# Attention in three stages of a hybrid layer kernel: probabilities turned per key block for four heads, two heads stacked in the output product, unsplit queries and keys turned, rotation moved to GpSimd

**Profile.** How to read it: one execution, slowest core, us unless ns; L and a number is a source line. 1 busy time by engine, 2 the same in 40 slices (tenths; PEclk the granted TensorE clock), 3 DMA queues, 4 the chain that set the end, 5 groups by cost and what they waited for, 6 DMA issues and landing times. The chain is left out here.

```text
span 3345.9 us, 56200 instructions
## 1 busy us (share of the span) xinstructions
PE 2988.4 (89%) x18450; PEld 2468.2 (74%) x18450; DVE 2210.2 (66%) x4564; ACT 1765.1 (53%) x3989; POOL 1241.3 (37%) x1399
## 2 busy tenths in 40 slices
PE   5799689999999889979999999977999999997998
PEld 3466477777777778867777777766777777776887
DVE  5554467676777656666767777766767767774666
ACT  3222166666666533326666666655656656663333
POOL 1565344344444212224444344324344444431221
PEclk9676599999999989979999999997999999997999
DMA  1000000000000011100000000000000000001110
GB/s 45 1 1 0 29 12 12 13 6 13 12 7 1 5 53 47 47 29 12 12 13 12 7 12 7 1 18 17 12 13 12 8 13 12 1 1 38 48 47 32
DMA packets 16243, 57.07 MB, mean 17 GB/s; under 512 B 2016, under 2 KB 4960, under 8 KB 15968
## 3 DMA queue, kind: packets, MB, share of 16 engines
q1 hardware_dynamic: 15968, 53.59, 4.8%
HBM read 52.54 MB, written 1.05 MB: 16 GB/s over the span
## 5 line engine op out<-in xcount | busy, mean ns | idle before, releaser
L467 ACT ACTIVATE pT_hi<-banks 128x384 fp32r<-128x384 f32 (+3 forms) x768 | 360.5, 469 | 762.4 <-PE banks L363 760.4
L595 POOL TENSOR_TENSOR oT_lo<-oT,oT_hi 128x512 fp32r<-128x512 f32 x192 | 245.7, 1280 | 1283.7 <-ACT oT_hi L490 1283.7
L526 DVE TENSOR_TENSOR pT_lo<-banks,pT_hi 128x384 fp32r<-128x384 f32 (+3 forms) x768 | 401.4, 523 | 473.3 <-ACT pT_hi L467 467.7
L363 PE MATMUL banks<-ident,prob 128*128 128x128 f32 x3456 | 528.2, 280 | 136.7 <-ACT prob L477 84.7
L375 PE MATMUL banks<-kT,qT 128*128 128x512 f32 (+3 forms) x2304 | 606.6, 372 | 1.7 <-ACT kT L503 1.7
L363 PEld LDWEIGHTS banks<-ident,prob 128*128 128x128 f32 x3456 | 393.2, 141 | 281.0 <-DVE pT_lo L526 84.9
L537 DVE TENSOR_REDUCE nmax<-banks 128x1 f32<-128x768 f32 (+7 forms) x768 | 574.5, 748 | 25.2 <-PE banks L378 20.8
L477 ACT ACTIVATE prob<-banks,nmax 128x768 f32<-128x768 f32 (+7 forms) x768 | 573.6, 747 | 3.9 <-DVE nmax L537 3.9
L375 PEld LDWEIGHTS banks<-kT,qT 128*128 128x128 f32 x2304 | 384.0, 194 | 40.3 <-issue 2.8
L443 PE MATMUL banks<-pT_hi,v 128*128 128x512 f32 x864 | 342.5, 396 | 0.3 <-ACT rec_rows L509 0.2
L446 PE MATMUL banks<-pT_lo,v 128*128 128x512 f32 x864 | 341.7, 395 | 0.0
(11 more groups left out here) (195 smaller groups left out, 6689.8 us busy)
## 6 DMA issues: line engine op xcount, KB each, us to landing
w_raw<-in_experts SPq DMA_DIRECT2D x32, 768.0 KB, 4.3
wo_raw<-in_ffn_wo SPq DMA_DIRECT2D x16, 512.0 KB, 3.3
wqkv_raw<-in_ffn_wqkv SPq DMA_DIRECT2D x16, 384.0 KB, 3.1
wo_raw<-in_attn_wo SPq DMA_DIRECT2D x8, 512.0 KB, 3.3
wqkv_raw<-in_attn_wqkv SPq DMA_DIRECT2D x8, 384.0 KB, 3.1
mb_w_in<-in_w_in SPq DMA_DIRECT2D x1, 1344.0 KB, 7.7
x_res<-in_x SPq DMA_DIRECT2D x1, 1024.0 KB, 5.4
rope<-in_ffn_rope SPq DMA_DIRECT2D x2, 512.0 KB, 3.8
```

The lines of the kernel that those rows point to most:

```text
L363: ins = pe.transpose(pt[bank][:, j * P:(j + 1) * P], prob[i2][:, jj * P:(jj + 1) * P], c.ident[:, :])
L467: a.activation(pT_hi[n2 % 2][:, 0:tiles, h2, :], turned(bank, tiles), ACT.Copy).then_inc(phi0_done, 1)
L526: v.tensor_tensor(pT_lo[n2 % 2][:, 0:tiles, h2, :], turned(bank, tiles), pT_hi[n2 % 2][:, 0:tiles, h2, :].bitcast(F32), ALU.subtract).then ...
L595: g.tensor_tensor(oT_parts[1][:, :, :], oT[:, :, :], oT_parts[0][:, :, :].bitcast(F32), ALU.subtract).then_inc(olo_done, 1)
```

**Old kernel.**

- time, median of 3: 3335.71 us (3332.93 to 3336.69)
- span of the profiled execution: 3345.9 us
- PE busy: 2988.4 us (89%)
- DVE busy: 2210.2 us (66%)
- ACT busy: 1765.1 us (53%)
- POOL busy: 1241.3 us (37%)

**Reference program.**

```python
HQ, HKV, HD = 32, 8, 64
q = rope(h @ Wq)          # (1024, 32, 64), per attention stage
k = rope(h @ Wk)          # (1024, 8, 64)
v = h @ Wv                # (1024, 8, 64)
scores = q @ k.T * HD ** -0.5, causal      # query head h uses key head h // 4
p = softmax(scores, -1)
x = x + (p @ v).reshape(1024, 32 * 64) @ Wo
# whole: x += ssm(ln(x)); x += ffn(ln(x)); x += attn(ln(x)); x += ffn(ln(x))
# ffn holds one of the attentions, then 16 experts with top-4 gates
```

**Modification.** The weights of the output product lie two heads high (`_paired`), so a step's output product is six matmuls over 128 rows of two heads each in place of twelve. For that the two halves of the values' product (the rows of hi values and the rest) are added on VectorE, which puts odd heads into the upper partitions (`pack`). The reciprocals are spread over 64 columns and turned with two transposes. Queries and keys are rotated on GpSimd from a copy that ScalarE makes, turned unsplit with three transposes, and split after that, on ScalarE and VectorE (`split_qk`). The probabilities of a whole step are kept, and one bank takes a key block of all four heads; the turns of a step are made one step later, in four quarters, and the values' products one quarter after them. The hi and lo parts live in a ring of six blocks. Added lines, with the lead cut; those that they replace stand in the listing above.

```diff
+BODY_BLOCKS = 2 * sum(range(1, NT + 1))
+FIRST = 5
+RING = 6
+QUARTERS = {nb: [nb // 4 + (s < nb % 4) for s in range(4)] for nb in range(1, NT + 1)}
...
+    shared, o_ps = banks[:, 6, :], banks[:, 7, :]
+    op_ps, rec_ps = shared[:, 0:D], shared[:, D:2 * D]
...
+    NQ, NQK = G * HD, (G + 1) * HD
...
+raw = [sb(f"qkv_raw{i}", [P, GW]) for i in range(2)]
+products = [[sb(f"rope_{x}{i}", [P, 5, HD]) for x in ("a", "b")] for i in range(2)]
+qk = [sb(f"qk{i}", [P, 3, P]) for i in range(2)]
+qT = [sb(f"qT{i}", [P, PAIRS, 2, P], F32R) for i in range(2)]
...
+prob = [sb(f"prob{i}", [P, G, L]) for i in range(2)]
+pT_hi, pT_lo = (sb(f"pT_{x}", [P, RING, G * P], F32R) for x in ("hi", "lo"))
...
+rec = sb("rec", [P, 2, G, HD])
+main = sb("o_main", [HD, G * P])
+packed = sb("o_packed", [P, PAIRS, P])
+oT = sb("oT", [P, PAIRS * P])
+oT_parts = [sb(f"oT_{part}", [P, PAIRS * P], F32R) for part in ("hi", "lo")]
...
+def blocks(m, part):
+    sizes = QUARTERS[tile(m) + 1]
+    lo = sum(sizes[:part])
+    return [(BLOCKS_BEFORE[m] + j, j) for j in range(lo, lo + sizes[part])]
...
+def turning(n, s):
+    return (n - 1, s - 1) if s else (n - 2, 3)
...
+        def scores(n, h, it):
+            if h == 0:
+                pe.wait_ge(qlo_done, at(qlo_done, n, 1, it))
+            n2, h2 = two_back(n, h)
+            if real(n2, it):
+                pe.wait_ge(exp_done, at(exp_done, n2, h2 + 1, it))
+            par, s_ps, width = group(n) % 2, s_of(h), (tile(n) + 1) * P
+            for lo in range(0, width, 512):
+                hi = min(lo + 512, width)
+                for part in range(2):
+                    pe.matmul(s_ps[:, lo:hi], qT[n % 2][:, h // 2, h % 2, :], kT[par][:, part, lo:hi],
+                              start=part == 0, stop=part == 1 and hi < width)
+            pe.matmul(s_ps[:, width - P:width], c.ident16[:, :], c.causal16[:, :],
+                      start=False, stop=True).then_inc(s_done, 1)
+        def shared_free(n, it):
+            if real(n - 3, it):
+                pe.wait_ge(norm_done, at(norm_done, n - 3, 1, it))
+            if real(n - 4, it):
+                pe.wait_ge(add_done, at(add_done, n - 4, 1, it))
+        def project(n, it):
+            m = n + 2
+            t = tile(m)
+            if t == 0:
+                pe.wait_ge(w.lo_done[0], w.at(w.lo_done[0], group(m), 1, it))
+            if real(n - 3, it):
+                shared_free(n, it)
+            elif real(n, it):
+                pe.wait_ge(qlo_done, at(qlo_done, n, 1, it))
+            elif real(n + 1, it):
+                pe.wait_ge(raw_done, at(raw_done, n + 1, 1, it))
+            for i, (k, (hp, wp)) in enumerate((k, ps) for k in range(DK) for ps in PASSES):
+                ins = pe.matmul(shared[:, 0:GW], h_parts[hp][:, k, t * P:(t + 1) * P],
+                                wqkv[group(m) % 2][wp][:, k, :], start=i == 0, stop=i == 3 * DK - 1)
+            ins.then_inc(proj_done, 1)
+        def turn_qk(n, it):
+            m = n + 1
+            if real(n + 2, it):
+                pe.wait_ge(raw_done, at(raw_done, n + 2, 1, it))
+            else:
+                shared_free(n, it)
+            pe.wait_ge(rope_done, at(rope_done, m, 1, it))
+            for i in range(3):
+                ins = pe.transpose(shared[:, i * P:(i + 1) * P], qk[m % 2][:, i, :], c.ident[:, :])
+            ins.then_inc(tq_done, 1)
+        def output(n, it):
+            if real(n + 1, it):
+                pe.wait_ge(qlo_done, at(qlo_done, n + 1, 1, it))
+            else:
+                shared_free(n, it)
+            m = n - 3
+            if real(m, it):
+                pe.wait_ge(olo_done, at(olo_done, m, 1, it))
+                if tile(m) == 0:
+                    pe.wait_ge(w.lo_done[1], w.at(w.lo_done[1], group(m), 1, it))
+                for i, (j, (op, wp)) in enumerate((j, ps) for j in range(PAIRS) for ps in PASSES):
+                    ins = pe.matmul(op_ps, oT_parts[op][:, j * P:(j + 1) * P], wo[group(m) % 2][wp][:, j, :],
+                                    start=i == 0, stop=i == 3 * PAIRS - 1)
+                ins.then_inc(op_done, 1)
+            m = n - 2
+            if real(m, it):
+                pe.wait_ge(rec_done, at(rec_done, m, 1, it))
+                for j in range(PAIRS):
+                    ins = pe.transpose(rec_ps[:, j * P:(j + 1) * P],
+                                       rec[:, m % 2, 2 * j:2 * j + 2, :].rearrange("p x d -> p (x d)"), c.ident[:, :])
+                ins.then_inc(rc_done, 1)
...
+        def turn(m, part, it):
+            for b, j in blocks(m, part):
+                if j == 0:
+                    pe.wait_ge(exp_done, at(exp_done, m, G, it))
+                if it is not None or b >= 2:
+                    pe.wait_ge(lo_done, at_block(lo_done, b - 2, it))
+                for h in range(G):
+                    ins = pe.transpose(pt[b % 2][:, h * P:(h + 1) * P],
+                                       prob[m % 2][:, h, j * P:(j + 1) * P], c.ident[:, :])
+                ins.then_inc(t_done, 1)
+        def values(m, part, it):
+            V, last = vv[group(m) % 2], tile(m)
+            for b, j in blocks(m, part):
+                if j == 0:
+                    pe.wait_ge(rope_done, at(rope_done, m, 1, it))
+                    if real(m - 1, it):
+                        pe.wait_ge(pack_done, at(pack_done, m - 1, 1, it))
+                pe.wait_ge(hi_done, at_block(hi_done, b, it))
+                pe.matmul(o_ps, V[:, j, 1:3, :].rearrange("p a d -> p (a d)"), pT_hi[:, b % RING, :],
+                          start=j == 0, stop=False)
+                pe.wait_ge(lo_done, at_block(lo_done, b, it))
+                pe.matmul(o_ps, V[:, j, 0:2, :].rearrange("p a d -> p (a d)"), pT_lo[:, b % RING, :],
+                          start=False, stop=j == last).then_inc(pv_done, 1)
...
+            for s in range(4):
...
+                    scores(n, s, it)
+                if s == 0 and real(n + 2, it):
+                    project(n, it)
+                if s == 1 and real(n + 1, it):
+                    turn_qk(n, it)
+                if s == 3 and (real(n - 3, it) or real(n - 2, it)):
+                    output(n, it)
+                m, part = turning(n, s)
+                if real(m, it):
+                    turn(m, part, it)
+                m, part = turning(n, s - 1) if s else turning(n - 1, 3)
+                if real(m, it):
+                    values(m, part, it)
...
+            for s in range(4):
+                if s == 0 and real(n - 3, it):
+                    m = n - 3
+                    a.wait_ge(norm_done, at(norm_done, m, 1, it))
+                    a.activation(oT_parts[0][:, :], oT[:, :], ACT.Copy).then_inc(ohi_done, 1)
+                if s == 0 and real(n + 2, it):
+                    m = n + 2
+                    a.wait_ge(proj_done, at(proj_done, m, 1, it))
+                    if real(n, it):
+                        a.wait_ge(rope_done, at(rope_done, n, 1, it))
+                    a.activation(raw[m % 2][:, :], shared[:, 0:GW], ACT.Copy).then_inc(raw_done, 1)
+                if s == 2 and real(n - 2, it):
...
+                    a.wait_ge(pv_done, at_block(pv_done, last_block(m), it))
+                    a.activation(main[:, :], o_ps[0:HD, :], ACT.Copy).then_inc(main_done, 1)
+                if s == 2 and real(n + 1, it):
+                    m = n + 1
+                    t = tile(m)
+                    a.wait_ge(tq_done, at(tq_done, m, 1, it))
+                    for x in range(2):
+                        half = slice(x * HD, (x + 1) * HD)
+                        a.activation(qT[m % 2][half, :, x, :],
+                                     shared[half, 0:2 * P].rearrange("p (j n) -> p j n", j=PAIRS), ACT.Copy,
+                                     scale=float(HD) ** -0.5)
+                    a.activation(kT[group(m) % 2][:, 0, t * P:(t + 1) * P], shared[:, 2 * P:3 * P],
+                                 ACT.Copy).then_inc(qhi_done, 1)
+                m, part = turning(n, s)
+                if real(m, it):
+                    for b, j in blocks(m, part):
+                        a.wait_ge(t_done, at_block(t_done, b, it))
+                        if it is not None or b >= RING:
+                            a.wait_ge(pv_done, at_block(pv_done, b - RING, it))
+                        a.activation(pT_hi[:, b % RING, :], pt[b % 2], ACT.Copy).then_inc(hi_done, 1)
+                if real(n, it):
+                    width = (tile(n) + 1) * P
+                    a.wait_ge(max_done, at(max_done, n, s + 1, it))
+                    a.activation(prob[n % 2][:, s, 0:width], s_of(s)[:, 0:width], ACT.Exp,
+                                 bias=nmax[:, s:s + 1], scale=1.0,
+                                 accum_out=sums[:, n % 2, s:s + 1]).then_inc(exp_done, 1)
...
+        def maximum(n, h, it):
+            v.wait_ge(s_done, at(s_done, n, h + 1, it))
+            v.tensor_reduce(nmax[:, h:h + 1], s_of(h)[:, 0:(tile(n) + 1) * P],
```

(178 more changed lines are left out.)

113 lines of the change are left out of this document (6 added, 107 removed).

**Outcome.** Change in run time: +11.4%.

| | before | after |
|---|---|---|
| time, median | 3334.32 us | 3719.14 us (3711.42 to 3728.17) |
| ratio | | 1.1138 (95%: 1.11 to 1.1175) |
| first attention stage, normalization to normalization | 11.56 us a step | 13.45 us a step |

The step is the distance between the first and the last normalization of the stage in the trace, over 63: 435.2 to 1163.4 us before, 443.8 to 1291.2 us after. The 1.9 us more, over 192 steps, are 363 of the 385 us.

The account below looks back on a forecast made before the run. The prediction took TensorE to bound the attention stages. Less TensorE work (235 us) plus vanished waits (150) minus new waiting (210) gave 175 us won: 3160 us, with 3010 to 3300 us in 8 of 10 cases.

Parts of the forecast that it names:

- TensorE bounds the attention stages, so work taken from it counts.: Attention stages: TensorE busy 736 of 800 us, VectorE 556; less TensorE work was to save 235 us in all.
- The amount of 1.2 us a step: Work leaving TensorE: six of twelve output matmuls, 0.7 us a step, and five of ten small transposes, 0.5 us.
- The waits before the turns of probabilities go, up to 150 us.: TensorE's waits before those turns, 0.77 us a step, should mostly go, since turns come a step after their exponentials.
- VectorE stays near 8 us a step.: VectorE loses the rotation, gains packing, split and wider reciprocal, and stays near 8 us of each 11.5 us step.
- New waiting of 1.0 to 1.2 us a step.: Waiting added by work standing in line in a step's third quarter, allowed at 210 us in all.
- the line of copy, packing, maximum, rests and split: Third quarter: copy 0.63 us, packing about 0.69, maximum, rests 0.69 each, then the split the output product waits for.
- The prediction's strongest way to the other side: Line and shared bank hold TensorE over 2.4 us a step, clock falls from 0.97: about 3430 us; chance of slower 0.16.
- the forecast's gains of 235 and 150 us: Attention stages: 235 us from work leaving TensorE, up to 150 us from waits before the turns of probabilities.

**Why the prediction was wrong.**

The forecast was 3160 us, about 5% faster; the kernel took 3719.14 us, 11% slower than the 3334.32 us before.

**The main cause** is the order of the lists of ScalarE and VectorE. The copy of the values' product and that of the turned queries and keys stand behind the second quarter's exponential, that behind a maximum, and the maximum behind a reciprocal of 1.74 us; the split stands behind the rests of the blocks besides. TensorE waits for what comes of both. With the two copies put ahead of the exponential and the split right behind the packing, and nothing else changed, the kernel took 3387.69 us: 331 us less, of the 385 us that it had lost. With the reciprocal taken of four values too it took 3336.64 us, ratio 0.9979 (0.9953 to 1.0005) to the kernel before.

**TensorE bounds the attention stages, so work taken from it counts.** True of the kernel before: idle 0.8 us of a step of 11.56. False of the kernel after, idle 3.0 us of 13.45. The amount of 1.2 us a step was sized well: in the reordered kernel with the small reciprocal TensorE is busy 9.7 us a step, against 10.7 before. With the output product doubled again (six matmuls a step given back, on the small reciprocal) the time rose by 130 us, near the 135 of six matmuls at 0.117 us in 192 steps; that fits its place in the line through the shared bank, which no run tells apart from plain work.

**The waits before the turns of probabilities go, up to 150 us.** They shrank from 20.1 to 7.9 us in 300, which is from 0.77 to 0.35 us a step: the right direction, and about half of the size, some 80 us. New and larger ones came in their place.

**VectorE stays near 8 us a step.** This step failed. The text named a wider reciprocal and gave it no price. It took 1743 ns for 256 values a row, where four had taken 167: 1.58 us a step, and VectorE's busy time rose from 8.2 to 9.9 us. The other additions and removals did cancel: with the small reciprocal it is busy 399.6 of 600 us, steps of 12.8 us, 8.5 us each. "VectorE: DVE Perf Modes" of the Trainium skill, in its section on the fixed hardware budget, says that reciprocal is an iterative divide with a repeat count of 8; it gives no rate. The traces do: (1743 - 167) / 252 = 6.3 ns a value, against 687 / 512 = 1.3 ns in a product of two tensors. All wide reciprocals here read each of four values 64 times; none of 256 separate values was run.

The price was not mainly load. With the wide reciprocal kept but moved to the end of VectorE's last quarter the kernel took 3565.58 us, as with the small one (3559.56 us). In the kernel before the same wide reciprocal added 126 us, through a wait of its own.

**New waiting of 1.0 to 1.2 us a step.** This is the term that was mis-sized. From 500 to 1100 us TensorE waited 55.5 and 10.2 us ahead of the products with values and 42.4 us for the split keys, over 44.6 steps: 2.4 us a step, twice what was allowed. The forecast saw the line of copy, packing, maximum, rests and split, but began it where the product is complete. In the trace the product is complete at 608.03 us and its copy starts at 610.44. What stands in front of the first link, in the lists of the two engines, was left out.

It also counted one line where there are two: product, copy, packing, next products; and turned queries, copy, split, output product. Moving the two hand-overs forward one at a time brought little, 6 us (noise) for queries and keys and 67 us for the product's copy, and both together 223 us, all on top of the small reciprocal. A wait removed where another ends just behind it only changes its name in the table of waits.

**The clock.** The sum of the forecast had no term for it. The prediction's strongest way to the other side had TensorE held over 2.4 us a step by this line and the shared bank, and the clock falling, 3430 us. Both came in, and the loss was larger. With the forecast's gains of 235 and 150 us kept, 461 us of waiting give 3411 us, so those 3430 us left about 20 for the clock. From 500 to 1100 us the granted clock fell from 0.99 to 0.90. With two levels, 1.2 and 2.4 GHz, 0.90 is a fifth of the time at half speed; that would cost at most 13.45 x 0.2 / 2 = 1.3 us a step if TensorE worked all through it. The sum is close: 1.2 us less work, 2.2 us more idle and 1.9 us more in all leave 0.9 us of slower work, some 170 us in 192 steps. This part is worked out, no run had the gaps without the lower clock. "TensorE: Matmul & The Clock Gate" of the Trainium skill, in its section "What's actually happening", states that "the default state is throttled, and activity releases the throttle"; the trace agrees, at 0.50 in the 6 us behind a gap of 3.25 us. The clock came back as the waits went: 0.93 with the small reciprocal, 0.97 with the order mended too.

**Where the gain went.** Even with order and reciprocal mended, nothing is won: TensorE works 1.1 us less in a step and idles 0.9 us more. In the traces the steps of the three stages take 20 us less than before, and the stretches ahead of, between and behind them 14 us more. Of the idle time 34.6 us in 600, or 0.66 us a step, are for the packing, which must empty the one bank before the next step's product may start. The kernel before had no such copy and no packing between the product and the normalization. Whether a second bank would free this was not tried; all eight are in use.

**What to carry to other kernels.**

When work moves from the bounding engine to others, write down for each hand-over what stands ahead of it in the list of the engine that makes it, and how soon its data are ready; a copy that others wait for goes ahead of an exponential that nobody needs yet. Price every operation whose shape grows by its own row, the more so one that isn't an add or a multiply. Where a bounding engine has two waits in a step, test removing them together as well as singly, or each will look harmless.

**What the runs showed of the hardware that was not expected.**

A reciprocal on VectorE took 1743 ns for 128 x 256 values in fp32 (four a row, each read 64 times) and 167 ns for 128 x 4. A gap of 3.25 us in TensorE's work was followed by 6 us at a granted clock of 0.50, in which matmuls of 256 columns started 0.21 us apart in place of 0.11.
